# All eight experts' weights kept in SBUF; VectorE copies each tile's expert, and the dense experts are read in place

## The edit

The weights of all eight experts are loaded once into `big`, when the token-value tables there are no longer needed: V now runs first on SP for e = 0 to 7, two DMAs of 256 KB each, waiting only for `H.pe.w2` of b = 3. Section L is gone. In its place DVE has a phase K.0: it loads the tile's expert number into a register and copies 128 x 512 values of `w1`, then of `w2`, from `big` at a register's address into the same three pairs of buffers. These copies have the waits that the DMAs had, on tile n - 3. TensorE waits for the copies instead of the DMAs. The dense experts (J) read their weights in `big`, in place. Token tiles that lay in `big` move to `u`, `fs` and `sq`, and `hj` moves to `ht`. `ORDER` is rewritten for all engines: K.0 comes into DVE's list, X follows X on SP without L between, W comes behind X10, and the sections of neighbouring stages change places by a few positions.

```diff
-            def section_L(n, ph):
-                g, j = OF_TILE[n]
-                wait(sp, "Z.dve.ei", g)
-                e = sp.value_load(eid[g][0:1, j:j + 1], min_val=0, max_val=E - 1)
-                wait(sp, "K.pe.up", n - WAYS)
-                sp.dma_start(w1s[n % WAYS][:], a["ew1"].rearrange("p e f -> p (e f)")[:, bass.ds(e * FF, FF)])\
-                  .then_inc(s_w1s[n % WAYS], 16)
-                wait(sp, "K.pe2.down", n - WAYS)
-                sp.dma_start(w2s[n % WAYS][:], a["ew2"].rearrange("p e f -> p (e f)")[:, bass.ds(e * FF, FF)])\
-                  .then_inc(s_w2s[n % WAYS], 16)
...
             def section_V(e, ph):
                 wait(sp, "H.pe.w2", B - 1)
-                wait(sp, "J.pe.up1", e - WAYS)
-                wait(sp, "J.pe2.down", e - WAYS)
-                for k, src in enumerate((a["ew1"], a["ew2"])):
-                    sp.dma_start(jw[e % WAYS][:, k, :], src[:, e, :]).then_inc(s_jw[e % WAYS], 16)
+                sp.dma_start(rw1[:, e, :], a["ew1"][:, e, :]).then_inc(s_ew[e], 16)
+                sp.dma_start(rw2[:, e, :], a["ew2"][:, e, :]).then_inc(s_ew[e], 16)
...
-                    pe.wait_ge(s_w1s[n % WAYS], 16 * (n // WAYS + 1))
+                    wait(pe, "K.dve.w1", n)
...
-                    pe.wait_ge(s_w2s[n % WAYS], 16 * (n // WAYS + 1))
+                    wait(pe, "K.dve.w2", n)
...
             def section_K(n, ph):
                 g, j = OF_TILE[n]
+                if ph == 0:
+                    for k in range(E if n == 0 else 0):
+                        dve.wait_ge(s_ew[k], 32)
+                    wait(dve, "Z.dve.ei", g)
+                    e = dve.value_load(eid[g][0:1, j:j + 1], min_val=0, max_val=E - 1)
+                    wait(dve, "K.pe.up", n - WAYS)
+                    did(dve.tensor_copy(w1s[n % WAYS][:], big[:, bass.ds(e * FF, FF)]), "K.dve.w1", n)
+                    wait(dve, "K.pe2.down", n - WAYS)
+                    did(dve.tensor_copy(w2s[n % WAYS][:], big[:, bass.ds(e * FF + E * FF, FF)]), "K.dve.w2", n)
```

More of the change, by code:

```diff
@@ L113 @@
     "K.dve2": ["y"],
+    "K.dve": ["w1", "w2"],
     "K.pe": ["up"],
@@ L126 @@
     "sp": (
[4 rows of a table removed]
+        "V0.0 V1.0 V2.0 V3.0 V4.0 V5.0 V6.0 V7.0 X0.0 X1.0 X2.0 X3.0 X4.0 X5.0 X6.0 X7.0 X8.0 X9.0 X10.0 W0.0 "
+        "W1.0 W2.0 W3.0 W4.0 W5.0 W6.0 W7.0 W8.0 W9.0 U0.0 U1.0 W10.0 U2.0 U3.0"),
     "pool": (
[2 rows of a table removed]
[2 rows of a table added]
         "F3.3 I2.1 R1.3 R2.3 I3.1 R3.3 Y0.0 Y1.0 Y2.0 Y3.0"),
     "pe": (
[16 rows of a table removed]
-    "act": (
[12 rows of a table removed]
[16 rows of a table added]
+    "act": (
[12 rows of a table added]
     "dve": (
         "T0.0 T0.2 T1.0 A0.0 A0.4 T1.2 B0.1 B0.3 B0.5 T2.0 B0.7 A1.0 T2.2 C0.1 A1.4 T3.0 B1.1 B1.3 C0.3 B1.5 O0.0 "
[13 rows of a table removed]
[15 rows of a table added]
 }
@@ L294, in lm_tower @@
         ejn = few("ejn", [P, NT[0], E])
-        w1s = [sb("w1s%d" % i, [P, FF]) for i in range(3)]
-        w2s = [sb("w2s%d" % i, [P, FF]) for i in range(3)]
+        w1s = [sb("w1s%d" % i, [P, FF]) for i in range(WAYS)]
+        w2s = [sb("w2s%d" % i, [P, FF]) for i in range(WAYS)]
         la = sb("la", [P, PAIRS, S])
@@ L380, in lm_tower @@
         tv2 = big[:, E * FF:].rearrange("p (i f) -> p i f", i=E)
-        take = carve(big, 2 * E * FF)
-        xg0b = take([P, NT[0] - OWN, D])
-        xg1 = take([P, NT[1], D])
-        def tiles(g, j, m):
[L387 to L391, removed]
+        rw1 = big[:, 0:E * FF].rearrange("p (e f) -> p e f", e=E)
+        rw2 = big[:, E * FF:].rearrange("p (e f) -> p e f", e=E)
+        rest = [x[:].rearrange("p t c -> p (t c)")[:, k * T * D:(k + 1) * T * D].rearrange("p (t c) -> p t c", t=T)
+                for x in (u, fs, sq) for k in range(2)]
+        homes = dict(zip([(g, j) for g, j, m in BATCHES if g or j >= OWN], rest))
+        def tiles(g, j, m):
+            if g or j >= OWN:
+                return homes[g, j // T * T][:, j % T:j % T + m, :]
+            return xg0[:, j:j + m, :]
+        hj = [ht[:].rearrange("p c s -> p (c s)")[:, i * FC * HALF * P:(i + 1) * FC * HALF * P]
+              .rearrange("p (c s) -> p c s", c=FC) for i in range(2)]
         s1_i = few("s1_i", [P, 2, T])
@@ L512, in lm_tower @@
         s_ys = [ctx.enter_context(nc.semaphore("s_ys%d" % g)) for g in range(2)]
-        s_w2s = [ctx.enter_context(nc.semaphore("s_w2s%d" % i)) for i in range(WAYS)]
-        s_w1s = [ctx.enter_context(nc.semaphore("s_w1s%d" % i)) for i in range(WAYS)]
-        s_jw = [ctx.enter_context(nc.semaphore("s_jw%d" % i)) for i in range(WAYS)]
+        s_ew = [ctx.enter_context(nc.semaphore("s_ew%d" % e)) for e in range(E)]
         s_yg = [ctx.enter_context(nc.semaphore("s_yg%d" % b)) for b in range(B)]
@@ L601, in section_U @@
                              h[:, b * T:(b + 1) * T, :]).then_inc(s_out, 16)
-            each("sp", {"X": section_X, "L": section_L, "W": section_W, "V": section_V, "U": section_U})
+            each("sp", {"X": section_X, "W": section_W, "V": section_V, "U": section_U})
             sp.wait_ge(s_out, 16 * B)
@@ L1016, in section_J @@
             def section_J(e, ph):
-                w = jw[e % WAYS]
                 if ph == 0:
@@ L1021, in section_J @@
                         wait(pe, "I.act.xT", B - 1)
-                        pe.wait_ge(s_jw[e % WAYS], 32 * (e // WAYS + 1))
+                        pe.wait_ge(s_ew[e], 32)
                         for k in range(2):
                             c = 2 * n + k
-                            last = pe.matmul(p[:, k * HALF * P:(k + 1) * HALF * P], w[:, 0, c * P:(c + 1) * P],
+                            last = pe.matmul(p[:, k * HALF * P:(k + 1) * HALF * P], rw1[:, e, c * P:(c + 1) * P],
                                              xT_i[:, HALF * P:], start=True, stop=True)
@@ L1033, in section_J @@
                             last = pe.matmul(p[:, t * P:(t + 1) * P], hj[e % 2][:, c, t * P:(t + 1) * P],
-                                             w[:, 1, c * D:(c + 1) * D], start=(c == 0), stop=(c == FC - 1))
+                                             rw2[:, e, c * D:(c + 1) * D], start=(c == 0), stop=(c == FC - 1))
                     did(last, "J.pe2.down", e)
```

## The program it belongs to

```python
x_norm = _layernorm(x, ln_g, ln_b)
logits = xf @ gate_w                                  # xf: 2048 tokens x 128
probs = jax.nn.softmax(logits, axis=-1)
dispatch_w, expert_idx = jax.lax.top_k(probs, 2)
combine = sum(one_hot(expert_idx, 8) * dispatch_w)    # (tokens, experts)
for e in range(8):
    h = gelu(xf @ w1[e] + b1[e])                      # 128 -> 512
    y = h @ w2[e] + b2[e]                             # 512 -> 128
    out = out + combine[:, e:e+1] * y
return x + out
```

## The kernel as it stood

| what | value |
|---|---|
| median of 3 runs | 477.74 us (475.48 to 479.73) |
| the profiled execution's own time | 472.98 us |
| its span, first to last instruction | 471.3 us |
| PE busy | 397.6 us (84%) |
| DVE busy | 280.9 us (60%) |
| ACT busy | 213.8 us (45%) |
| POOL busy | 137.6 us (29%) |
| HBM read, written | 40.18 MB, 12.98 MB |

### Its profile

One profiled execution on the slowest core, in us unless ns is written; L12 is line 12 of the kernel. 1 busy time (PEld: TensorE's weight loads), 2 busy tenths in 40 slices (PEclk: granted clock), 3 DMA queues, 4 the chain that ended last, 5 costly groups with the idle time before them and its releaser, 6 DMA issues.

```text
span 471.3 us, 8956 instructions
## 1 busy us (share of the span) xinstructions
PE 397.6 (84%) x2864; PEld 311.8 (66%) x2864; DVE 280.9 (60%) x905; ACT 213.8 (45%) x456; POOL 137.6 (29%) x139
## 2 busy tenths in 40 slices
PE   3547959989999999999999975979898898867963
PEld 2335747574488655885578634869798787866863
DVE  1388798799998689878987699323611011012322
ACT  1229376717636436322632351355543455534421
POOL 7743051431301250021642366010300000064343
PEclk9986979999999999999999995998979899999988
DMA  5999200000000000000400012424655778897542
GB/s 153 351 376 428 113 0 2 3 0 1 1 1 1 2 1 1 1 2 1 156 24 1 11 36 73 140 58 130 198 182 183 237 235 269 248 302 231 185 153 67
DMA packets 36117, 53.72 MB, mean 114 GB/s; under 512 B 5722, under 2 KB 20065, under 8 KB 34793
## 3 DMA queue, kind: packets, MB, share of 16 engines
q1 hardware_dynamic: 33512, 47.66, 30.1%
q0 software_dynamic: 2560, 5.52, 3.9%
HBM read 40.18 MB, written 12.98 MB: 113 GB/s over the span
## 4 chain that ended last, share of the span: by engine, by line
PE 36%; issue 22%; DVE 18%; POOL 9%; DMA 6%; SPq 4%; ACT 4%; POOLq 0%; DVEq 0%; ACTq 0%
POOL qkv L743 4%; PE bank L882 3%; PE bank L935 3%; DMA qkv<-experts_out,arena 3%; PE bank L948 3%; PE bank L964 3%; PE bank L987 2%; PE bank L920 2%; POOL dealt L729 2%; PE bank L980 2%; PE bank L972 2%; DVE h L1729 2%; PE bank L929 2%; SPq L567 2%; SPq L568 2%
## 5 line engine op out<-in xcount | busy, mean ns | idle before, releaser
L1275 ACT ACTIVATE arena<-bank,arena 128x128 f32<-128x128 f32 x168 | 47.9, 371 | 62.8 <-PE bank L1062 62.2
L743 POOL DMA_INDIRECT qkv<-experts_out,arena x28 | 26.5, 946 | 98.7 <-issue 80.2
L1070 PE MATMUL bank<-w2s,arena 128*128 128x128 f32 x336 | 48.0, 290 | 1.3 <-ACT arena L1275 1.3
L1070 PEld LDWEIGHTS bank<-w2s,arena 128*128 128x128 f32 x336 | 44.4, 205 | 2.3 <-ACT arena L1275 1.1
L729 POOL DMA_INDIRECT dealt<-xy,arena x28 | 32.5, 1161 | 29.2 <-DVE arena L1662 21.5
L1717 DVE COPY big<-bank 128x128 f32<-128x128 f32 x22 | 6.3, 290 | 46.6 <-PE bank L1070 46.6
L1062 PE MATMUL bank<-big,w1s 128*128 128x128 f32 x176 | 24.1, 281 | 10.2 <-DMA w1s<-in_ew 7.1
L1062 PEld LDWEIGHTS bank<-big,w1s 128*128 128x128 f32 x176 | 21.3, 191 | 12.5 <-issue 6.5
L1062 PE MATMUL bank<-arena,w1s 128*128 128x128 f32 x160 | 24.1, 299 | 5.9 <-DMA w1s<-in_ew 5.9
L935 PE MATMUL bank<-xT_f,wq 128*128 128x512 f32 x64 | 28.9, 597 | 0.0
L1062 PEld LDWEIGHTS bank<-arena,w1s 128*128 128x128 f32 x160 | 21.8, 211 | 7.3 <-issue 4.9
(11 more groups left out here) (266 smaller groups left out, 959.2 us busy)
## 6 DMA issues: line engine op xcount, KB each, us to landing
w1s<-in_ew SPq DMA_DIRECT2D x42, 256.0 KB, 3.5
w2s<-in_ew SPq DMA_DIRECT2D x42, 256.0 KB, 3.5
dealt<-lb SPq DMA_DIRECT2D x7, 1024.0 KB, 13.3
big<-in_tv SPq DMA_DIRECT2D x2, 2048.0 KB
big<-in_ew SPq DMA_DIRECT2D x16, 256.0 KB, 4.6
big<-dealt SPq DMA_DIRECT2D x22, 64.0 KB, 2.0
arena<-dealt SPq DMA_DIRECT2D x20, 64.0 KB, 1.8
experts_out<-arena SPq DMA_DIRECT2D x5, 256.0 KB, 4.1
```

The source lines that it names most:

```text
L743: pool.indirect_dma_start(yg[:, k, t, :], None, ys[g], bass.IndirectOffsetOnAxis(ap=posi[g][:, k, at:at + 1], axis=0)).then_inc(s_yg[b], 16)
L1070: last = pe.matmul(p[:, 0:D], hid[n % 2][:, c * P:(c + 1) * P], w2s[n % WAYS][:, c * D:(c + 1) * D], start=(c == 0), stop=(c == FC - 1))
L1275: last = act.activation(hid[n % 2][:, c * P:(c + 1) * P], of("K.up", n)[:, c * P:(c + 1) * P], ACT.Gelu, bias=eb1[:].rearrange("p e c -> p ...
```

## Forecast, written ahead of the run

The prediction took SP's weight-load loop, then the serial tail, to bound the kernel. Tile 30's end 391 + wait 4.1 + tail 57.4 = 452.5 of span, 18.8 less than 471.3; median about 459, range 447 to 470.

## On the chip

The edit saved 7.2% of the run time.

| | before | after |
|---|---|---|
| median of runs, us | 476.61 (475.28 to 479.73, 4 runs) | 442.62 (441.72 to 443.62, 4 runs) |
| profiled execution, us | 472.98 | 443.62 |
| its span, us | 471.3 | 441.5 |
| PE, DVE busy, share of the span | 84%, 60% | 88%, 70% |
| HBM read | 40.18 MB | 18.16 MB |

The change makes the kernel faster: ratio 0.928, 95% interval 0.922 to 0.934, that is 34.0 us. HBM read fell by 22.0 MB, which is 84 DMAs of 262,144 bytes; the "some 23" MB that the prediction expected to be left does not follow from its own 21.5 MB.

What follows compares the result with a forecast made beforehand.

Steps and rivals of the forecast that it cites:

- rival 4: Tiles of group 0: ACT's latency between up and down products cost the 24 us, not SP's loads; near 474 us, chance 0.04.
- the loop that the prediction worked out: SP's weight loads waiting on earlier tiles' products: 9.18 us for 4 tiles, 2.30 a tile, against 1.78 of PE work.
- The tiles' stretch: The 31 tiles of group 0, from the first tile at 310.3: forecast to end at 391, between 383 and 411.
- bill for DVE of 78.8 us: DVE's work in the tiles' stretch: 23.0 present work, 26.0 copies, 23.3 register loads if none is hidden, 6.5 waits.
- the floor of 383.1: Earliest end of tile 30 by PE's work alone: 72.8 us, without the dense up product of expert 2.
- The wait of 4.09: From tile 30's last result leaving PE to the first gather: 4.09 us, forecast to stay.
- The tail: From the first gather to the span's end, four serial rounds of gathers and adds: 58.45 us before, net 1 less forecast.
- 3.2 in full: Tail: the most that shorter gather landings could save once weight loads no longer share the DMA engines, 2.2 + 1.0.
- The price of the copies beside the gathers: Tail: ten copies of tiles 37 to 41 on DVE slow POOL's gathers; 2.2 us taken, bounds nothing and 14.3.
- Rival 2: Tail: copies on DVE beside the gathers hold up POOL, 2 to 12 us above the forecast, 461 to 471; chance 0.12.
- The 469: Forecast in us if a register load takes the page's some 600 ns: bare loads cost 10 us more.
- Rivals 1 and 3: Tiles' stretch: DVE becomes the bound, copies 0.74 and loads bare, 479 (0.06); or register loads stop DVE, 501 (0.04).

Runs made afterwards that it cites:

- e4: The kernel before with six instead of three pairs of buffers for the tiles' weights, all DMAs as they were: 468.75 us, ratio 0.984.
- e7: The kernel before with six pairs of weight buffers and the token-tile loads issued by POOL instead of SP: 463.85 us, ratio 0.976.
- e3: The kernel after with two more copies of the same size per tile on DVE, into buffers nobody reads: 447.63 us, ratio 0.941.
- e2: The kernel after with the register load of the expert's number done twice per tile on DVE: 445.86 us, ratio 0.937.
- e8: The kernel before, unchanged, profiled once more to see the spread: its profiled execution took 477.25 us.
- e6: The kernel after with the old lists of PE, ACT, POOL and DVE, copies put in by a rule, SP's list new: 455.19 us, ratio 0.961.

## Review

### Why the prediction was wrong in size

**What bounds the kernel** was read rightly. SP's loads were the loss, not ACT's latency (rival 4): e4 takes part of the weight waits away and e7 all of them with no copy at all, PE then runs at 1.79 us a tile, and in e7 ACT's name stands on 0.8 us of its waits. What the prediction had only for the start, that SP is busy with X and L, is larger than it said: with six buffers SP's issue time still holds PE, and moving X gave 4.9 us more. Six buffers alone, against the loop that the prediction worked out, gave 7.7 us.

**The step that failed** is "The tiles' stretch", with its bill for DVE of 78.8 us and 391 for the end of tile 30. It ended at 382.30, 0.8 before the floor of 383.1 that the same paragraph had worked out for PE. Three terms of the bill were mis-sized. The loads: 31 x 0.75 = 23.3 "if none is hidden"; e3's turn leaves nothing for one load, and e2 shows 0.61 bare only with two. The waits, 6.5: where DVE waits, PE is the one that sets the pace. The copies: 31 x 2 x 0.42 = 26.0, with 0.42 the duration of the earlier trace rows; e3's turn gives 0.34 from start to start, 21.1. The trace of before had this step in its DVE timeline, behind the very operation that the prediction took 0.42 from:

```profile
268.99 0.42 DVE L1526 TENSOR_SCALAR la<-la 128x512 f32<-128x512 f32 x1
269.33 0.16 DVE L1576 TENSOR_TENSOR arena<-arena 128x4 f32<-128x4 f32 x1
```

The copies alone would not have misled: 23.0 + 26.0 = 49.0 is far under PE's 72.8, and it took the 29.8 us of loads and waits to bring the bill above it. With the loads and waits at nothing and the copies at 21.1, 44.1 is left, and the window has 44.33. That the two agree so closely is luck: with PE setting the pace each copy counts with its whole 0.43 (60 copies, 25.9 us), and the rest of DVE's work in the window is less than before's 23.0. The bill added up an upper bound and then took it as the forecast, though the prediction's own range for a load began at nothing and ACT's row showed it hidden. The later of floor and bill would have been the right choice only with a bill of likely prices; this one was made of upper ends.

**The loads** cost nothing, as forecast: 16 DMAs of 256 KB, in the median 5.9 us from issue to landing, in the slices around 230 us, long before tile 0; W behind X10 delayed nothing that shows, as the first gather came 3.64 us after tile 30, and the first tile started at 310.14.

**The wait of 4.09** became 3.64.

**The tail** was forecast at 57.4 and took 55.56. The landings gave 2.26 + 1.06 + 0.02 = 3.3, as the "3.2 in full" of the prediction. The price of the copies beside the gathers was put at 2.2. Its upper bound, 14.3, came from the 2.39 of the earlier trace rows, which stood beside two one-input operations and a scan of 1.22 us, not beside one copy. What the copies do cost shows in single gathers:

```profile
388.50 1.09 POOL L731 DMA_INDIRECT qkv<-experts_out,arena  x1 [0.30 <-issue]
```

and in the 1.21 at 400.83 above, but the mean of all 28 is 0.964 us against 0.946 before: 0.5 us in all. As a group on the page:

```profile
L731 POOL DMA_INDIRECT qkv<-experts_out,arena x28 | 27.0, 964 | 63.6 <-issue 48.5
```

Rival 2, and with it the Trainium skill's page "SBUF — State Buffer", section "SBUF: two separate sides", is borne out in part: two gathers beside copies took 0.15 and 0.27 us longer than the usual 0.94, none was held for the length of a whole copy, and a third was not slowed although a copy ran inside it:

```profile
392.40 0.95 POOL L731 DMA_INDIRECT qkv<-experts_out,arena  x1 [0.30 <-issue]
392.58 0.43 DVE L1710 COPY w2s<-big 128x512 f32 x1 [3.26 <-PE bank L1057]
```

The Trainium skill's page "DMA: Bandwidth & Descriptors", section "Latency and other measured facts", puts a register load at some 600 ns; on DVE the row has 304. The 469 that I worked out from the page was off for the same reason as my own bill, which took every load as bare: even e2's two loads in a row, twice 304 ns, cost 3.2 us in all.

**Rivals 1 and 3** fall with e2 and e3: even twice the copies, or twice the loads, leave DVE under PE's pace (turns of 1.64 and 1.57 us against 1.79).

**The sum.** In the profiled executions' own time the forecast was 454.2 and the result 443.6. The 10.6 are 8.7 in the stretch, 0.4 in the wait, 1.8 in the tail, less 0.4, since 2.1 us lie around the span now where 1.7 did. In the medians the miss is 16.4, and the other 5.8 are the base: before's profiled execution lay 4.8 below the median that I added back, after's lay 1.0 above its own. e8 shows that such a difference is spread of one kernel.

**The order** got a price only at the first tile, "give or take 2 us", and the 1.7 of the dense product in PE's floor. e6 gives it 12.6, part of which is my rule for the copies. The floor of 383.1 had more of the order's gain in it without naming it: no waits in the first half, where the old order has 3.0 us of them even with copies.

### What to carry to other kernels

Bill an engine by the step from start to start in a run of its instructions, and a register load at nothing as long as the engine has work queued ahead of it; when a bill built of upper ends comes out above another engine's floor by a little, take the floor and keep the bill for the range. Keeping read-only weights on the chip paid here in three places: the buffers' loop, the issuing queue's own time, and, in the tail, the landings of the gathers. The first two could be had with more buffers and a second issuing queue as well (e7). After a stretch is at its floor, look at the serial tail: one more buffer there gave 8 to 11 us.

### What the runs showed that I had not expected

- A 128x512 f32 copy within SBUF on DVE lasts 0.42 to 0.43 us, but the next instruction starts after 0.34; for the 128x128 read-out from a bank both are about 0.28 to 0.29.
- A register load on DVE (0.30 us and 0.19 of register arithmetic) ran entirely behind the copies queued ahead; two in a row left 0.61 us bare.
- SP spends 1.6 us on issuing a tile's two weight DMAs with its register load. POOL took over the token loads at 1.14 us each (303.30 to 304.44 in e7), next to SP's 1.09.
- The landing of a gather depends on what else the DMA engines carry: 2.45 us in the kernel after, with them 0.17 busy in the first round, 4.71 before and 6.67 in e7, with them 0.88 to 0.95 busy. It isn't the busy share alone: before has the higher share and the shorter landing.
- A gather (0.94 us alone) beside copies on DVE took between 0.95 (392.40) and 1.21 us (400.83); over all 28 the mean rose from 0.946 to 0.964.
